# A feed-forward by pairs of tiles with seven block products for eight, dequantisation one turn earlier, and norm statistics taken at the residual

**Profile.** How to read it: one execution, slowest core, us unless ns; L and a number is a source line. 1 busy time by engine, 2 the same in 40 slices (tenths; PEclk the granted TensorE clock), 3 DMA queues, 4 the chain that set the end, 5 groups by cost and what they waited for, 6 DMA issues and landing times.

```text
span 1154.0 us, 21331 instructions
## 1 busy us (share of the span) xinstructions
PE 1067.8 (93%) x7488; PEld 568.6 (49%) x7488; DVE 773.4 (67%) x1488; ACT 474.5 (41%) x761; POOL 498.5 (43%) x461
## 2 busy tenths in 40 slices
PE   0795879999999999999999999999999949999998
PEld 0574435455555545455555545555555534455454
DVE  8996767667676767767676766767676586554642
ACT  5343436453644545363454546345453622010010
POOL 0554007464654736465473646546374642000000
PEclk9998889999999999999999999999999968999999
DMA  3576551323414232331424233142413371223231
GB/s 98 194 250 210 170 143 29 94 43 78 73 53 96 45 92 41 79 73 49 96 47 94 36 83 66 54 80 61 99 32 70 57 273 46 84 81 109 73 109 55
DMA packets 160988, 104.28 MB, mean 90 GB/s; under 512 B 128960, under 2 KB 147520, under 8 KB 160960
## 3 DMA queue, kind: packets, MB, share of 16 engines
q1 hardware_dynamic: 160960, 103.92, 34.4%
HBM read 49.36 MB, written 29.10 MB: 68 GB/s over the span
## 4 chain that ended last, share of the span: by engine, by line
PE 56%; DVE 15%; POOL 14%; issue 11%; ACT 3%; DMA 1%; POOLq 0%; ACTq 0%; DVEq 0%; SPq 0%
PE bank L410 48%; POOL s_work L1246 8%; PE bank L401 4%; POOL s_work L1255 4%; DVE s_work L925 3%; DVE s_weights L909 1%; ACT s_work L710 1%; POOL s_work L1250 1%; DVE s_work L930 1%; PE bank L455 1%; DVE s_work L1052 1%; PE bank L481 1%; DVE s_work L1027 1%; DVE s_work L1024 1%; DVE s_work L1031 1%
## 5 line engine op out<-in xcount | busy, mean ns | idle before, releaser
L410 PE MATMUL bank<-s_weights,s_work 128*128 128x512 f16 x3840 | 865.1, 382 | 10.4 <-DVE s_work L938 8.3
L410 PEld LDWEIGHTS bank<-s_weights,s_work 128*128 128x128 f16 x3840 | 369.9, 98 | 434.4 <-issue 9.5
L1246 POOL TENSOR_TENSOR s_work<-s_work 128x512 f32<-128x512 f32 x232 | 299.4, 1291 | 94.2 <-ACT s_work L728 83.0
L728 ACT ACTIVATE s_work<-s_work 128x512 f32<-128x512 uint16 x248 | 173.2, 717 | 126.8 <-POOL s_work L1246 73.0
L1250 POOL TENSOR_TENSOR s_work<-s_work 128x512 f32<-128x512 f32 x64 | 66.8, 1043 | 253.0 <-DVE s_work L1027 253.0
L681 ACT ACTIVATE s_work<-bank 128x512 f16<-128x512 f32 x128 | 69.4, 592 | 178.4 <-PE bank L401 177.4
L703 ACT ACTIVATE s_work<-s_work 128x512 f32<-128x512 f32 x64 | 40.3, 630 | 245.1 <-POOL s_work L1250 245.1
L938 DVE SCALAR_TENSOR_TENSOR s_work<-bank,s_work 128x512 f16<-128x512 f32 x128 | 82.7, 686 | 27.2 <-ACT s_work L681 26.6
L969 DVE SCALAR_TENSOR_TENSOR s_work<-bank,s_work 64x512 f16<-64x512 f32 x64 | 44.1, 689 | 83.1 <-ACT s_work L695 82.7
L1024 DVE TENSOR_TENSOR s_work<-bank,s_mask 128x512 f32<-128x512 f32 x64 | 44.1, 689 | 76.1 <-PE bank L455 75.1
L1234 POOL TENSOR_TENSOR s_work<-s_work,s_eps 128x1 f32<-128x1 f32 x32 | 6.1, 192 | 185.4 <-DVE s_work L948 185.4
(11 more groups left out here) (89 smaller groups left out, 927.4 us busy)
## 6 DMA issues: line engine op xcount, KB each, us to landing
s_work<-h_scratch SPq DMA_DIRECT2D x48, 512.0 KB, 3.9
s_work<-s_work SPq DMA_DIRECT2D x384, 64.0 KB, 2.1
s_work<-in_w_t SPq DMA_DIRECT2D x32, 512.0 KB, 4.6
h_scratch<-s_work SPq DMA_DIRECT2D x32, 512.0 KB, 3.0
out_h<-s_work SPq DMA_DIRECT2D x16, 512.0 KB, 2.9
wf_scratch<-s_work SPq DMA_DIRECT2D x15, 256.0 KB, 2.7
s_weights<-wf_scratch SPq DMA_DIRECT2D x4, 960.0 KB, 12.9
s_work<-in_c_t SPq DMA_DIRECT2D x16, 128.0 KB, 2.6
```

The lines of the kernel that those rows point to most:

```text
L410: last = nc.tensor.matmul(bank[:, :], x[:, xp, k], w(k, wp, half), start=(k == 0 and n == 0), stop=(k == KT - 1 and n == 2))
L728: nc.scalar.activation(dq_term[:, v % 2] if v else dq_w, dq_mask[:, v % 4], ACT.Copy, scale=dq_lut[:, v:v + 1]).then_inc(S["dq_termed"], 1)
L1246: Gp.tensor_tensor(dq_w, dq_w, dq_term[:, v % 2], ALU.add).then_inc(S["dq_sum"], 1)
```

**Old kernel.**

- median of 3 runs: 1154.29 us (1153.14 to 1154.49)
- the profiled execution: 1155.75 us, span 1154.0 us, mean granted clock 0.973
- PE busy: 1067.8 us (93%), 7488 matmuls
- DVE busy: 773.4 us (67%)
- ACT busy: 474.5 us (41%)
- POOL busy: 498.5 us (43%)

**Reference program.**

```python
def _L0_ffn_ref(x, qweight, lut4, lut8, bias):
    ...
    w_l = dequant_kbit(qweight, lut4, B_L)
    ...
    y_l = jnp.einsum('bsi,oi->bso', x, w_l)
    ...
    y = jnp.where(mask[..., None], y_h, y_l) + bias
    return y
h = _L0_tok_ref(L0_tok_A_abslog, L0_tok_A_phase, x, 1024)
h = h + _L0_attn_ref(_layernorm(h, axis=-1), L0_attn_wq, L0_attn_wk, L0_attn_wv, L0_attn_wo)
h = h + _L0_ffn_ref(_layernorm(h, axis=-1), L0_ffn_qweight, L0_ffn_lut4, L0_ffn_lut8, L0_ffn_bias)
```

**Change tried.** The feed-forward takes two tiles at a time and computes their 2 x 2 blocks (128 rows, 512 of the contraction, 512 outputs) by seven block products. Four sums of input blocks (S1 to S4) are formed and split by VectorE and ScalarE; four sums of weight blocks (T1 to T4) are formed during dequantisation, and the stored weights grow from four to seven blocks. Each block product stays in one of four PSUM banks until VectorE has added it where it belongs; one shared sum (u2) is added by GpSimd, which also adds the bias. The dequantisation of a slice runs one turn earlier, the first beside the first projections and none in the last turn. The mean and variance for the second norm are taken from the residual at the end of each turn and kept, rather than from the tile read back in the feed-forward. The last turn prepares both tiles of the first pair.

```diff
--- before.py
+++ after.py
...
+QUADS = 7
+JS = DQ_STEPS // 2
+PAIRS = TILES // 2
+OB = P // 2
...
-        wf_dram = nc.dram_tensor("wf_scratch", (P, 4 * 2, DQ_STEPS, P), F16, kind="Internal").ap()
+        wf_dram = nc.dram_tensor("wf_scratch", (JS, P, QUADS * 2 * 4 * OB), F16, kind="Internal").ap()
...
+        m1_out, u2_out = C(F32, HALF), C(F32, HALF)
+        hc = [half[:, i] for half in (hc_first, hc_second) for i in range(4)]
+        flat = weights.rearrange("p k s o -> p (k s o)")
+        wf = flat[:, 0:JS * QUADS * 2 * 4 * OB].rearrange("p (j q s k o) -> p j q s k o", j=JS, q=QUADS, s=2, k=4)
+        x_comb = flat[:, 14 * 2 * L:16 * 2 * L].bitcast(F32).rearrange("p (n l) -> p n l", n=4)
+        xq = flat[:, 16 * 2 * L:30 * 2 * L][:, 0:2 * QUADS * 2 * HALF].rearrange("p (r q s k t) -> p r q s k t", r=2, q=QUADS, s=2, k=4)
+        A11, A12, A22, S2, S1, S3, S4 = range(QUADS)
+        T3, T2, T4, T1, B11, B21, B22 = range(QUADS)
+        PRODUCTS = ((A11, B11), (A12, B21), (S2, T2), (S1, T1), (S3, T3), (S4, B22), (A22, T4))
         banks = [ctx.enter_context(nc.psum_tensor(f"bank{i}", [P, HALF], F32)) for i in range(8)]
         G, M = banks[0:3], banks[3:7]
         out_bank = banks[7]
         O_BANKS = (out_bank, M[0])
+        Z = (M[2], M[3], M[1], G[2])
+        P_BANKS = (M[0], out_bank, G[0], G[1])
+        def p_bank(g, n):
+            return P_BANKS[(QUADS * g + n) % 4][:, :]
...
+            def load_wf(j):
+                sp.wait_ge(S["dq_stored"], 16 * (j + 1))
+                sp.dma_start(wf[:, j].rearrange("p q s k o -> p (q s k o)"), wf_dram[j]).then_inc(S["wf_loaded"], 16)
...
+            def c_transposes(t):
+                g, b = t // 2, t % 2
+                pe.wait_ge(S["cxn_ready"], t + 1)
+                if g:
+                    pe.wait_ge(S["c_comb"], 4 * g)
+                    pe.wait_ge(S["ca_lo"], 3 * g)
+                transpose8(xn[:, b], Z[2 * b], Z[2 * b + 1], S["cxt_pe"])
...
                     product(G[0], o_t, O, 0, S["wo_pe"])
-                    if qkv:
-                        weight_transposes(t)
+                if qkv:
+                    weight_transposes(u)
+                if att:
                     product(G[1], o_t, O, 1, S["wo_pe"])
...
+            def quad_product(g, n):
+                x, w = PRODUCTS[n]
+                if x in (A11, A12, A22):
+                    pe.wait_ge(S["ca_lo"], 3 * g + x + 1)
+                else:
+                    pe.wait_ge(S["cs_lo"], 4 * g + x - S2 + 1)
+                for k in range(4):
+                    for m, (xp, wp) in enumerate(((0, 0), (0, 1), (1, 0))):
+                        last = nc.tensor.matmul(p_bank(g, n), xq[:, g % 2, x, xp, k], wf[:, :, w, wp, k], start=(k == 0 and m == 0),
+                                                stop=(k == 3 and m == 2))
+                last.then_inc(S["f_pe"], 1)
+            def pair(g):
+                for n in range(QUADS):
+                    count = QUADS * g + n
+                    if count >= 4:
+                        pe.wait_ge(S["f_out"], count - 3)
+                    elif count >= 2:
+                        pe.wait_ge(S["h1_ready"], 2 * TILES - 3 + count)
+                    quad_product(g, n)
+                    if n in (1, 3) and g < PAIRS - 1:
+                        c_transposes(2 * g + 2 + n // 2)
+            pe.wait_ge(S["wf_loaded"], 16 * JS)
+            for g in range(PAIRS):
                 pair(g)
...
+            def x_hi(g, x, src, done):
+                if g >= 2:
+                    act.wait_ge(S["f_pe"], QUADS * (g - 1))
+                nc.scalar.activation(xq[:, g % 2, x, 0].rearrange("p k t -> p (k t)"), src, ACT.Copy, scale=XS).then_inc(done, 1)
+            def first_tile(g):
+                for z, x in ((0, A11), (1, A12)):
+                    act.wait_ge(S["cxt_pe"], 4 * g + z + 1)
+                    x_hi(g, x, Z[z][:, :], S["ca_hi"])
+            def second_tile(g):
+                act.wait_ge(S["cxt_pe"], 4 * g + 3)
+                if g:
+                    act.wait_ge(S["cs_lo"], 4 * g)
+                nc.scalar.activation(x_comb[:, 0], Z[2][:, :], ACT.Copy).then_inc(S["a21_copied"], 1)
+                act.wait_ge(S["cxt_pe"], 4 * g + 4)
+                x_hi(g, A22, Z[3][:, :], S["ca_hi"])
+                for n, x, at in ((2, S2, 2), (1, S1, 1), (3, S3, 3), (4, S4, 0)):
+                    act.wait_ge(S["c_comb"], 4 * g + n)
+                    x_hi(g, x, x_comb[:, at], S["cs_hi"])
...
+            def m1_copy(g):
+                act.wait_ge(S["f_pe"], QUADS * g + 1)
+                if g:
+                    act.wait_ge(S["f_out"], QUADS * g - 4)
+                nc.scalar.activation(m1_out, p_bank(g, 0), ACT.Copy, scale=1.0 / (XS * WS)).then_inc(S["m1_copied"], 1)
+            for g in range(PAIRS):
+                m1_copy(g)
+                if g < PAIRS - 1:
+                    first_tile(g + 1)
+                    second_tile(g + 1)
...
+            def stats_c(t):
+                if not (isinstance(t, int) and t == 0):
+                    dve.wait_ge(S["crstd_ready"], t)
+                norm_stats(h_res, statc, mvc, t, (S["h1_ready"], 2 * t + 2), S["cln_step"], S["cvar_ready"])
...
+                dve.wait_ge(S[f"hc_loaded_{t % SLOTS}"], 16 * (t // SLOTS) + 16)
+                V.tensor_scalar(xn[:, b], hc[t % SLOTS], ln_all[:, t, 0:1], ln_all[:, t, 1:2], ALU.subtract,
                                 ALU.mult).then_inc(S["cxn_ready"], 1)
-            def bias_c(t, slot):
-                dve.wait_ge(S["cxn_ready"], t + 1)
-                V.tensor_tensor(hc[:, slot], hc[:, slot], bias, ALU.add).then_inc(S["cb_ready"], 1)
+            def x_lo(g, x, src, ready, count, done):
+                dve.wait_ge(ready, count)
+                V.scalar_tensor_tensor(xq[:, g % 2, x, 1].rearrange("p k t -> p (k t)"), src, XS,
+                                       xq[:, g % 2, x, 0].rearrange("p k t -> p (k t)"), ALU.mult, ALU.subtract).then_inc(done, 1)
+            def first_tile(g):
+                for z, x in ((0, A11), (1, A12)):
+                    x_lo(g, x, Z[z][:, :], S["ca_hi"], 3 * g + x + 1, S["ca_lo"])
+            def comb(g, n):
+                out, p, q = ((1, Z[3][:, :], x_comb[:, 0]), (2, x_comb[:, 1], Z[0][:, :]), (3, Z[0][:, :], x_comb[:, 0]),
+                             (0, Z[1][:, :], x_comb[:, 2]))[n]
+                dve.wait_ge(S["a21_copied"], g + 1)
+                dve.wait_ge(S["ca_hi"], 3 * g + 3)
...
+                V.tensor_tensor(x_comb[:, out], p, q, ALU.subtract if n else ALU.add).then_inc(S["c_comb"], 1)
+            def comb_lo(g, x):
+                x_lo(g, x, x_comb[:, {S1: 1, S2: 2, S3: 3, S4: 0}[x]], S["cs_hi"], 4 * g + x - S2 + 1, S["cs_lo"])
+            def second_lo(g):
+                x_lo(g, A22, Z[3][:, :], S["ca_hi"], 3 * g + 3, S["ca_lo"])
...
-                    V.scalar_tensor_tensor(dq_t[:, :, 1], out_bank[:, :].rearrange("p (k o) -> p k o", k=4), WS, dq_t[:, :, 0],
-                                           ALU.mult, ALU.subtract).then_inc(S["dqt_lo"], 1)
+                    dve.wait_ge(S["dqt_hi"], u + 1)
+                    o = out_bank[:, :].rearrange("p (h n) -> p h n", h=2)
+                    if odd:
+                        V.scalar_tensor_tensor(dq_t[:, B21:B22 + 1, 1], o, WS, dq_t[:, B21:B22 + 1, 0], ALU.mult,
+                                               ALU.subtract).then_inc(S["dqt_lo"], 1)
+                        V.tensor_tensor(dq_c[:, 0], o[:, 1], dq_c[:, 0], ALU.subtract).then_inc(S["dq_comb"], 1)
+                        V.tensor_tensor(dq_c[:, 1], o[:, 1], dq_c[:, 1], ALU.subtract).then_inc(S["dq_comb"], 1)
+                        dve.wait_ge(S["dq_comb"], 4 * j + 3)
+                        V.tensor_tensor(dq_c[:, 2], o[:, 0], dq_c[:, 1], ALU.subtract).then_inc(S["dq_comb"], 1)
+                    else:
+                        dve.wait_ge(S["dq_kept"], j + 1)
+                        V.scalar_tensor_tensor(dq_t[:, B11, 1], o[:, 0], WS, dq_t[:, B11, 0], ALU.mult,
+                                               ALU.subtract).then_inc(S["dqt_lo"], 1)
+                        V.tensor_tensor(dq_c[:, 1], dq_c[:, 0], o[:, 0], ALU.subtract).then_inc(S["dq_comb"], 1)
+                def dq_comb_lo():
+                    dve.wait_ge(S["dqc_hi"], t + 1)
+                    if odd:
+                        V.scalar_tensor_tensor(dq_t[:, T1, 1], dq_c[:, 1], WS, dq_t[:, T1, 0], ALU.mult,
+                                               ALU.subtract).then_inc(S["dqc_lo"], 1)
+                    else:
+                        V.scalar_tensor_tensor(dq_t[:, T3:T4 + 1, 1], dq_c, WS, dq_t[:, T3:T4 + 1, 0], ALU.mult,
+                                               ALU.subtract).then_inc(S["dqc_lo"], 1)
...
                 if att:
-                    dve.wait_ge(S["dq_step"], DQ * (t + 1))
-                    dq_masks(0, 4)
                     masked(0)
+                dq_masks(0, 4)
+                if att:
```

(240 more changed lines are left out.)

315 lines of the change are left out of this document (148 added, 167 removed).

**After the run.** The edit saved 1.1% of the run time.

The changed kernel takes 1140.2 us (1137.96 to 1142.98) against 1154.03 us in the same comparison: a ratio of 0.9885, 95% interval 0.9867 to 0.9902. Its profiled execution spans 1141.2 us, 12.8 us less than the one before.

The account below looks back on a forecast made before the run. TensorE was taken to set the end in both the turns and the feed-forward. From 1154.3 us, -21.5 (feed-forward), -2 (last turn), +4 (first turn) and +4 (turns) gave 1138.8, so 1139 us, range 1128 to 1152.

Parts of the forecast that it names:

- Feed-forward: Feed-forward stage: 84 matmuls per pair of tiles instead of 96, 19.9 us on TensorE, VectorE keeping up; -21.5 us.
- allowance for GpSimd: Feed-forward: VectorE's norms slowed beside a busy GpSimd, 1.75 us instead of 814 ns, so perhaps 17.3 us per pair, not 15.4.
- First turn: First turn: dequantisation of the first slice enters a stretch with TensorE busy 28 of 35 us and VectorE 24; +4 us.
- Turns: Turns: statistics and weight combinations add about 3.4 us of VectorE work each, mostly hidden; 0.3 us in 14 turns, +4 us.
- Last turn: Last turn: dequantisation with four masks of 2.34 us leaves, one norm and eight transposes come in; -2 us.
- The strongest way to slower: VectorE's order, slowed by GpSimd, holds feed-forward pairs at 22.5 us, statistics lengthen turns 0.6 us; about 1165 us; slower 0.12.

**Why the prediction was right, and which of its terms were off.**

The main cause: the feed-forward is paced by TensorE's matmuls, and the change has 84 of them for two tiles in place of 96. The stage went from 179.6 to 157.4 us. Putting 12 matmuls per pair back into the changed kernel took it to 1161.3 us, 21.1 us up, with 22.47 us per pair as before the change; taking an eighth of the matmuls out of the kernel before, and nothing else, took it to 1133.95 us, 20.4 us down. 96 matmuls at 0.216 us are 20.7 us. In the Trainium skill, TensorE: Matmul & The Clock Gate, section "Wait — 56ns, not 53.3ns?", 512 columns are given 215.7 ns back to back at 2.4 GHz; the traces agree, with 5.18 us for 24.

Forecast was 1139 us as the sum of four terms, and 1140.2 us was measured. That the total came so near is in part luck, since the terms fared unequally:

- **Feed-forward, forecast -21.5 us: -22.1 measured.** The forecast asked whether VectorE could follow, with 15.4 us of work per pair, or 17.3 if GpSimd slowed its norms, against 19.9 on TensorE. It had 14.3 (100.56 us in 140), and TensorE was never idle. The allowance for GpSimd was not needed: the norms there took 806 ns, as before.
- **First turn, forecast +4 us: +7.1 measured.** This term was mis-sized (0.2 us of the 7.1 lie ahead of the first transposes, where two executions differ anyway). It was judged from busy shares (TensorE 28 of 35 us, VectorE 24), which don't show the order. Dequantising the first slice puts 15 dependent sums on GpSimd, and TensorE waits 6.6 us for the last one ahead of a transpose that stands in front of the first product of the first attention turn. With that slice made on 8 columns only, the product came 6.7 us earlier and the kernel took 1135.1 us, 5.1 us less.
- **Turns, forecast +4 us: +3.9 measured**, as 0.7 to 0.8 us in five of twelve turns and 0.3 us in a sixth, where the forecast spread 0.3 us over every turn. It named the mechanism, that the mask chain starts behind VectorE's added work. Before, VectorE was 1.56 us early for the first mask of the attention scores; statistics and combinations together use that up where three weight combinations fall due. With the statistics taken over 16 columns, every turn took 50.8 us again, and the kernel 1136.2 us, 4.0 us less.
- **Last turn, forecast -2 us: -1.7 measured, by two errors that cancel.** From the residual of the last turn but one (926.58 us before, 940.93 after) to the first feed-forward product the kernel gained 5.0 us, more than forecast; no run shows how much of it is the masks. Ahead of it, it lost 3.3 us that the forecast did not see: the four first loads of weights (896 KB each) were put ahead of the key stacking and of the residual's load in one queue. Behind them the 12 stacking transfers took 11.9 us to issue instead of 7.8, and VectorE waited 7.5 us for the residual. With those loads issued after the residual's load the kernel took 1137.2 us, 3.0 us less, and by the traces 4.1 us of the last turns came back.

So the added costs are +11 us where +8 were forecast, and the saving on TensorE carries them. The strongest way to slower, VectorE holding a pair at 22.5 us, did not come: VectorE waited for TensorE ahead of its evacuations, 20.6 us in all from 990 to 1135 us.

**What to carry to other kernels.**

Where a stage's chain is one engine alone and its busy time fills the window, fewer instructions there count in full, and the price of what is moved to others is read from the slack at each meeting point, not from busy shares. A pipeline shifted by a turn has a new first turn: count its dependent chain, not its busy time. When loads are moved, look where they stand in the queue, and what is issued behind them: here it was the issue of small transfers that grew, and not the time of the load that was waited for.

**What the runs showed of the hardware.**

A norm by VectorE and a sum by GpSimd got in each other's way, and the one that started first kept its time. In the last turn before the change GpSimd's sum started first:

```profile
946.13 4.41 POOL L1246 TENSOR_TENSOR s_work<-s_work 128x512 f32<-128x512 f32 x3
...
946.20 1.75 DVE L980 TENSOR_SCALAR s_work<-s_work 128x1024 f32<-128x1024 f32 x1 [0.59 <-POOL s_work L1236]
```

The first of these three sums took 1.27 us and the norm 1.75. In the feed-forward of the changed kernel it is the other way round; the first two lines are from the fourth pair, the last is from the eighth, which has no norm at that place:

```profile
1049.00 0.81 DVE L1073 TENSOR_SCALAR s_work<-s_work 128x1024 f32<-128x1024 f32 x1
1049.17 1.77 POOL L1490 TENSOR_TENSOR s_work<-s_work 128x512 f32<-128x512 f32 x1 [4.97 <-DVE s_work L1333]
...
1127.80 1.27 POOL L1490 TENSOR_TENSOR s_work<-s_work 128x512 f32<-128x512 f32 x1 [15.42 <-DVE s_work L1333]
```

The norm starts 0.17 us ahead and takes 0.81 us, as it does at 1000.82 us, where GpSimd was idle; GpSimd's sum takes 1.77 us, against 1.27 us for the same sum without a norm beside it. The norm is VectorE's next instruction behind the one that releases the sum, and the order is the same in all six pairs that have a norm there. The Trainium skill, SBUF — State Buffer, section "SBUF: two separate sides", calls the port pair that the two engines share an "exclusive lock, not a bandwidth split": against a VectorE instruction in a two-port mode or with two SBUF inputs, whichever starts first holds it for the whole instruction, and the other blocks. The two traces agree on which of the two is lengthened; in the feed-forward it was by 0.50 us, where 0.64 us of the norm were left, and no trace shows the mode in which the norm ran. That the slower sum costs nothing here is shown by TensorE's full window, 140.00 us busy of 140.
